# Sixteen places instead of four for finished edge rows ahead of their scatter, in a two-layer graph network

## The edit

`Oe` grows from 4 to 16 places (from 4 KB to 16 KB in each of the 128 partitions), and `scattered` from 4 to 16 semaphores. ScalarE now waits for a place from unit 16 on, in place of from unit 4 on. The transfers, the copies, their sizes and the order of the lists of all engines are the same; GpSimd waits for 16 semaphores in place of 4 at the end.

```diff
@@ -1287,7 +1287,8 @@
-            Oe = sb(c, "Oe", [P, RING, GROUPS, D])
+            HELD_OUT = 16
+            Oe = sb(c, "Oe", [P, HELD_OUT, GROUPS, D])
@@ -1324,7 +1325,7 @@
-            scattered = sems(c, "scattered4")
+            scattered = sems(c, "scattered4", HELD_OUT)
@@ -1424,10 +1425,10 @@
-                            in_=Oe[:, i % RING, g, :], in_offset=None, bounds_check=last_row,
-                            oob_is_err=False).then_inc(scattered[i % RING], 16)
-                for s in range(RING):
-                    eng.wait_ge(scattered[s], 16 * GROUPS * len(range(s, EU, RING)))
+                            in_=Oe[:, i % HELD_OUT, g, :], in_offset=None, bounds_check=last_row,
+                            oob_is_err=False).then_inc(scattered[i % HELD_OUT], 16)
+                for s in range(HELD_OUT):
+                    eng.wait_ge(scattered[s], 16 * GROUPS * len(range(s, EU, HELD_OUT)))
@@ -1485,8 +1486,10 @@
-                        await_slot_free(eng, scattered, t, 7, 16 * GROUPS)
-                        eng.activation(Oe[:, t.slot(7)].rearrange("p g d -> p (g d)"),
+                        u = t.unit(7)
+                        if u >= HELD_OUT:
+                            eng.wait_ge(scattered[u % HELD_OUT], 16 * GROUPS * (u // HELD_OUT))
+                        eng.activation(Oe[:, u % HELD_OUT].rearrange("p g d -> p (g d)"),
                                        pO[t.slot(7, 2)][:, 0:GROUPS * D], ACT.Copy).then_inc(oe_ready, 1)
```

## The computation

```python
h = jnp.maximum(_layernorm(x, axis=-1), 0.0)
proj = h @ W_kernel + W_bias
hh, Q, K, V = jnp.split(proj, 4, axis=-1)
edges = Q[dst] + K[src] + (edge_attr_64 @ We_kernel + We_bias)
eta = jax.nn.sigmoid(edges)
nodes = hh + segment_sum(eta * V[src], dst, num_segments=100000)
x = x + nodes
```

## The kernel as it stood

| What | Value |
|---|---|
| Time, median of 3 runs | 3551.72 us (3545.8 to 3559.52) |
| Time of the profiled execution | 3550.91 us |
| Span of its profile | 3549.1 us |
| Mean granted clock of TensorE | 0.898 |
| PE busy | 2797.6 us (79%) |
| DVE busy | 2770.1 us (78%) |
| POOL busy | 2133.6 us (60%) |
| ACT busy | 1693.5 us (48%) |
| Chain that ended last | POOL, line 1425, under 0.1% of the span |

### Its profile

The page is one execution under the profiler, slowest core; times in us unless marked ns, Lnnn a source line. Parts: engine busy times, 40 slices in busy tenths (PEclk is TensorE's granted clock), DMA queues, the critical chain, the costliest instruction groups (busy, mean ns, idle before and its releaser), DMA issues. The chain is left out here.

```text
span 3549.1 us, 50902 instructions
## 1 busy us (share of the span) xinstructions
PE 2797.6 (79%) x13860; PEld 1436.2 (40%) x13860; DVE 2770.1 (78%) x4486; ACT 1693.5 (48%) x3638; POOL 2133.6 (60%) x1964
## 2 busy tenths in 40 slices
PE   5776899899998977993399999466676568888887
PEld 0002455454454554441144444244444234444444
DVE  8994888988889864652156656799998679999997
ACT  5664555555555521441155555233332356666665
POOL 6777777777777722777400000688888775555555
PEclk9999999999999966996699999788887779999988
DMA  7884333333333203641133333566666444444442
GB/s 224 249 246 115 86 90 91 90 87 87 93 86 91 75 24 101 184 131 49 56 108 113 107 112 103 157 199 200 200 199 191 131 128 139 140 139 137 139 139 80
DMA packets 349504, 453.94 MB, mean 128 GB/s; under 512 B 82039, under 2 KB 183142, under 8 KB 349290
## 3 DMA queue, kind: packets, MB, share of 16 engines
q10 hardware_dynamic: 166014, 258.72, 22.7%
q1 hardware_dynamic: 120556, 133.74, 11.9%
q0 software_dynamic: 62720, 58.88, 8.3%
HBM read 287.97 MB, written 168.59 MB: 129 GB/s over the span
## 5 line engine op out<-in xcount | busy, mean ns | idle before, releaser
L461 POOL DMA_INDIRECT Gr<-in_x,gidx x784 | 830.0, 1059 | 257.8 <-issue 229.8
L1414 POOL DMA_INDIRECT Gr<-y_rows,gidx x392 | 493.7, 1259 | 614.7 <-DMA gidx<-in_src_groups 495.5
L1425 POOL DMA_INDIRECT out_rows<-Oe,sidx x392 | 421.1, 1074 | 273.5 <-ACT Oe L1489 179.6
L1070 POOL DMA_INDIRECT z_rows<-late,late_idx x264 | 256.8, 973 | 213.7 <-DMA late<-o_rows 128.2
L1107 ACT ACTIVATE R<-ps,b1c 128x512 f32<-128x512 f32 x294 | 202.2, 690 | 349.3 <-PE ps L1218 333.8
L1218 PE MATMUL ps<-XT,w 64*128 64x512 f32 x1176 | 294.1, 619 | 0.0
L1207 PE MATMUL ps<-R,w 128*64 128x512 f32 x1176 | 286.5, 608 | 1.2 <-ACT R L1107 0.7
L1156 DVE TENSOR_SCALAR R<-ps,b1c 128x512 f32<-128x512 f32 x294 | 220.6, 751 | 81.9 <-PE ps L1218 76.7
L772 DVE TENSOR_TENSOR_SCAN GM<-ps,GM,X_nodes 128x512 f32<-128x512 f32 x194 | 247.6, 1276 | 0.9 <-ACT ps L669 0.3
L1698 PE MATMUL ps<-wo,HD 128*128 128x64 f32 x784 | 160.8, 288 | 78.5 <-DVE AG L1653 78.4
L575 PE MATMUL ps<-HT,wlr 128*128 128x512 f32 x392 | 206.4, 651 | 19.7 <-ACT HH L659 19.6
(11 more groups left out here) (226 smaller groups left out, 6840.9 us busy)
## 6 DMA issues: line engine op xcount, KB each, us to landing
X_nodes<-in_x ACTq DMA_DIRECT2D x196, 256.0 KB, 3.1
X_edges<-x_ends ACTq DMA_DIRECT2D x196, 256.0 KB, 3.0
z_rows<-hn ACTq DMA_DIRECT2D x98, 256.0 KB, 2.1
x_ends<-Gr SPq DMA_DIRECT2D x98, 256.0 KB, 2.3
Zt<-z_rows SPq DMA_DIRECT2D x98, 256.0 KB
y_rows<-Y SPq DMA_DIRECT2D x98, 256.0 KB
Y_nodes<-y_rows ACTq DMA_DIRECT2D x98, 256.0 KB, 3.2
out_rows<-On ACTq DMA_DIRECT2D x98, 256.0 KB, 2.1
```

The costliest lines, as they stand in the source:

```text
L461: eng.indirect_dma_start(out=Gr[:, t.slot(), 2 * g + side, :], out_offset=None, in_=a["x"], in_offset=bass.IndirectOffsetOnAxis(ap=gidx[:, ...
L1070: eng.indirect_dma_start(out=z_rows, out_offset=bass.IndirectOffsetOnAxis(ap=late_idx[:, u, g:g + 1], axis=0), in_=late[:, u, g * D:g * D ...
L1414: eng.indirect_dma_start(out=Gr[:, i % RING, g, :], out_offset=None, in_=y_rows, in_offset=bass.IndirectOffsetOnAxis(ap=gidx[:, EU - 1 - i ...
L1425: eng.indirect_dma_start(out=out, out_offset=bass.IndirectOffsetOnAxis(ap=sidx[:, i, g:g + 1], axis=0), in_=Oe[:, i % RING, g, :], in_offs ...
```

## On the chip

Change in run time: -1.4%.

| | before | after |
|---|---|---|
| Time, median of 4 runs each | 3555.35 us (3545.8 to 3559.52) | 3501.63 us (3500.75 to 3506.12) |
| Ratio after / before, 95% interval | | 0.9855 (0.9831 to 0.9879) |
| Time of the profiled execution | 3550.91 us | 3500.75 us |
| Span of its profile | 3549.1 us | 3499.0 us |
| Mean granted clock | 0.898 | 0.903 |

A forecast was written before the change was run, and what follows sets the result against it. The prediction took VectorE to bound the undisturbed edges, at 7.33 us a unit. It summed 3551.7 us less the 48.6 us wait, and 1 us for small effects, to about 3504 us, between 3494 and 3518 us.

The forecast's parts named there:

- 1 us for all else: Whole kernel: 1 us added to 3551.7 - 48.6 for small losses and a saving at the start of the edges.
- the wait goes wholly: ScalarE's fifth copy of edge rows: its single wait of 48.60 us for the first scattered unit disappears with sixteen places.
- the sixteen places wouldn't all fill: Places of `Oe`, first copy to 2852.86 us: 78.9 us at 7.33 us a unit fill only about eleven of sixteen.
- eleven units in hand: GpSimd's backlog of copied edge units as its scatters begin: about eleven, from 78.9 us at 7.33 us each.
- GpSimd works off its backlog long before the end: GpSimd's scatters: 5.3 us a unit against 7.33 us of supply, so the backlog is gone long before the end.
- the end stays with VectorE's chain: End of the edges: VectorE, busy 198.16 us of 200, still bounds it, and it moves up by 48.6 us.
- The way to a slower kernel: Edges: less TensorE clock without the pause, 8.0 us a unit for 7.33, adds 62 us, giving 3565 us; slower: chance 0.02.
- A few microseconds were to be lost: Start of the edges, beside the last gathers: a few us lost; eleven copies in 79 us against 7.9 us each before.
- The restart of TensorE: TensorE after the gap: the cold restart, clock 0.60 in the gap, is saved in return; no separate size given.

## Afterwards

### Why the prediction was right

The main cause of the measured outcome is one wait. Before, with four places in `Oe`, ScalarE's fifth copy of finished edge rows stood for 48.6 us until the first scatter had emptied a place; that scatter came at 2846.74 us because GpSimd issues all 392 gathers ahead of it in its list. ScalarE works in order, so TensorE and VectorE stopped behind it: between 2800 and 2850 us VectorE was busy for 11.11 us of 50, and after the change for 49.15 us. With more places the wait is gone, and the time fell from 3555.35 to 3501.63 us. Three runs close it from other sides: with eight places one wait of 23.14 us is left and the time is 3526.15 us; with sixteen semaphores on four places the wait is 49.90 us and the time 3554.2 us; with four places and the first scatters moved ahead of the last 52 gathers no copy waits for a place, and the time is 3499.63 us. (The kernel before had a median of 3552.14 us beside these three.) So neither the number of places nor that of semaphores counts by itself, but that no copy has to stand behind the gathers.

The prediction gave 3504 us: the time before, less the wait of 48.6 us, and 1 us for all else. Its steps can be checked one by one on the two profiles, which are 50.1 us apart where the medians are 53.7 us apart; each term runs between the starts of ScalarE's copies:

| Term | before, us | after, us | gained, us |
|---|---|---|---|
| Start of the span to the first copy | 2773.98 | 2772.59 | 1.39 |
| First to fourth copy | 23.77 | 21.06 | 2.71 |
| Fourth to fifth copy | 55.11 | 7.31 | 47.80 |
| Fifth to last copy, 93 units | 681.31 | 680.52 | 0.79 |
| Last copy to the end of the span | 14.93 | 17.52 | -2.59 |
| Sum: the span | 3549.1 | 3499.0 | 50.1 |

That the wait goes wholly was right: it was put at 48.6 us and the interval that held it shrank by 47.80 us, to the pace of an undisturbed unit. That the sixteen places wouldn't all fill was right, though eleven units in hand was one too few: twelve copies are made before a place can be free. The first place comes free about 2855.6 us (first scatter at 2849.52 us, and 6.1 us from issue to the freed place, as before the change and with eight places), and the twelfth copy is at 2853.14 us, the thirteenth at 2861.49 us. Twelve places are therefore just enough, with some 6 us to spare: with twelve no copy waited for a place, and the kernel took 3504.07 us.

That GpSimd works off its backlog long before the end was right, but slower than put: 5.3 us a unit was taken from the 1.32 us between the starts of the last gather and the first scatter, beside an idle VectorE. Between 2862 and 2994 us 91 scatters took 132.6 us with their issue, 5.8 us a unit. GpSimd first waits for a copy again, for over 1 us, at 3134.79 us; that is 347 us ahead of the last copy, so the slip cost nothing.

That the end stays with VectorE's chain was right in effect: the 93 units after the pause took 7.33 us each before and 7.32 us after. The way to a slower kernel, a lower clock for TensorE without the pause and 8.0 us a unit, did not come about: between 3100 and 3300 us the granted clock was 0.92 in both.

The 1 us put in as a loss for all else did not hold: the other four terms of the table came to a gain of 2.3 us, and that it is so small is luck, as gains and a loss of 2.59 us cancel in part. A few microseconds were to be lost because the edges now run beside the last gathers, and they weren't: the first to the twelfth copy took 80.55 us, 7.32 us each. The restart of TensorE, whose granted clock was 0.60 in the gap, was to give something back once the gap was gone, and the 93 units after it became no more than 0.79 us shorter. What did differ are two terms not named: the first four units were 2.71 us quicker, ahead of the place where the two kernels part, and the end of the run 2.59 us longer. The first can't come from the wait. It goes with TensorE's clock: from the first to the fourth copy it was 0.86 in the kernel before and 1.00 in the kernel after; with twelve places the stretch took 21.11 us at 0.93, and with eight places, with sixteen semaphores on four places and with the reordered list it took 23.76 us at 0.86. As the reordered list has no wait either, a faster start isn't what the missing wait brings; why the clock differed stays open. The second fits the longer row of sixteen waits at the end, as from the last scatter's issue to the end of the span it took 11.82 and 11.83 us in the two kernels with sixteen semaphores; but two with four took 9.12 and 4.91 us (one with eight 5.9 us, one with twelve 11.1 us), so kernels alike in this differ more than that, and the cause of these microseconds stays open, too.

The Trainium skill, page "Perfetto Trace Analysis", section "Optimization Strategy", advises to look for the gaps on the engine to be filled and to find the semaphore that each waits on. The trace agrees: VectorE is busy for 198 of 200 us when undisturbed, and its one long gap in the edge part led to `scattered`. The same section takes a gap that repeats as a possible sign of too few buffers; here the buffers ran out in a single gap of 48.6 us that never came again.

### What to carry to other kernels

Where one engine's list holds two streams of transfers one after the other, and what the second stream carries away is produced before the first is through, a short ring between them turns the overlap into a stall of the engines that produce it. Its price can be read directly: one long wait on the ring's semaphore, which goes once the ring holds what is produced until the second stream starts (here 83 us at 7.3 us a unit, so twelve places; eight left half of the wait, and sixteen brought no more than twelve that could be shown). Reordering the list can bring the same without memory, here 3499.63 us with four places; the transfers put off must not be needed soon.

The Trainium skill, page "DMA: Bandwidth & Descriptors", section "Why a DMA increments its semaphore by 16 and not by 1", advises one semaphore for each slot in flight, since counts of two transfers on one semaphore can't be told apart. No run here shows such a mix-up; what the runs show is that more semaphores without more places change no time that could be measured, 3554.2 us against 3552.14 us.

### What the runs showed of the hardware that was not expected

GpSimd's indirect transfers take longer beside some of VectorE's instructions. Here are 32 of the last gathers in each kernel: first between 2804 and 2846 us of the kernel before, where VectorE stands still for most of the stretch, then between 2800 and 2846 us of the kernel after (busy us, mean ns, idle us before them):

```profile
L1414 POOL DMA_INDIRECT Gr<-y_rows,gidx x32 | 33.1, 1033 | 9.8 <-issue 9.8
```

```profile
L1415 POOL DMA_INDIRECT Gr<-y_rows,gidx x32 | 36.7, 1147 | 9.8 <-issue 9.8
```

They took 1147 ns each in place of 1033 ns: twelve of them 1.28 to 1.47 us, where before only two were so long, and the others 1.01 us. VectorE's own instructions kept their length (the scan at line 1656 took 1.26 us beside the gathers and beside the scatters). The trace of the kernel after also shows which instructions go with the long transfers. Two scatters, and what VectorE ran as each began (start us, length us, instruction):

```profile
2988.70 1.54 POOL L1426 DMA_INDIRECT out_rows<-Oe,sidx  x1 [0.30 <-issue]
2988.72 0.67 DVE L1370 SCALAR_TENSOR_TENSOR xc_edges<-s_edges,xf_edges 128x512 f32<-128x512 f32 x1
...
2990.55 0.97 POOL L1426 DMA_INDIRECT out_rows<-Oe,sidx  x1 [0.30 <-issue]
2990.51 0.65 DVE L1377 TENSOR_REDUCE vs_edges<-sq_edges 128x8 f32<-128x512 f32 x1
```

Line 1370 has two inputs in SBUF, the reduction at line 1377 has one. Of the 392 scatters, 120 had only line 1347, 1355, 1370 or 1638 beside them 0.2 us after their start, all four of them instructions of 512 columns with two inputs in SBUF; all 120 took 1.17 to 1.55 us. Of the other 272, 268 took at most 1.03 us and four 1.25 to 1.38 us. The load of the DMA engines also rose in this stretch, but it doesn't explain this, as long and short scatters take turns within a few us. GpSimd's busy time grew by 27.0 us over the run; 4.3 us of that are this part's gathers, 15.8 us its scatters, whose mean rose from 1074 to 1114 ns, and 5.2 us the gathers of an earlier stage that the change doesn't touch. None of it shows at the end, as GpSimd had time in hand. The Trainium skill, page "SBUF — State Buffer", section "Who interferes with whom", says that VectorE and GpSimd share one pair of ports, and that a VectorE instruction with two inputs in SBUF contends with a GpSimd instruction that reads SBUF. The trace agrees in that all 120 scatters beside such an instruction were long. The kernel's indirect transfers take their row numbers from SBUF; that this reading is what is held up is likely by that, but no run isolates it.
